# Pooled convolution as nine shift matmuls, gated expert sum on VectorE, and a new order of loads and groups

## The edit

- The pooled convolution stays with tokens on the partitions. Nine sums per tile (first row, all, last row, by first column, all, last column) are multiplied by their nine coefficients per channel, and nine PE products with 128x128 shift matrices accumulate in PSUM what used to be 25 additions; the result comes out by channel, and ACT adds the bias. POOL handles the border rows (`edge`), DVE the whole sum (`mid`).
- The shift matrices and the coefficients spread over the partitions are made at the start.
- The gate's scaling and the addition of an expert's output are one DVE instruction per tile that reads PSUM; ACT's scaling and POOL's addition are gone.
- x of tiles 0 and 1 is first in SP's queue; the constants are issued from ACT's queue. W1 is staged in half of the buffer of tile 2 instead of tile 1; its load waits for nothing. The load of that half of tile 2 is the one that waits for group 0.
- The groups are 1, 1, 2, 2, 2 tiles. The table of stage times that lays down the order is updated.

```diff
-GROUP_TILES = (1, 2, 2, 2, 1)
+GROUP_TILES = (1, 1, 2, 2, 2)
...
+FIRST, ALL, LAST = 0, 1, 2
+EDGES = slice(0, 3, 2)
+
+EDGE_TERMS = [(a, b) for a in (FIRST, LAST) for b in (FIRST, ALL, LAST)]
+MID_TERMS = [(ALL, b) for b in (FIRST, ALL, LAST)]
...
-STAGE_TILE, STAGE_ROW = 1, POOL // 2
+STAGE_TILE, STAGE_ROW = 2, POOL // 2
...
+        early = [(ident[:, :], ident_d), (cw[:, :, :], conv_w), (cls_col[:, :], cls_col_d),
+                 (cls_h[:, 0, :], cls_row[0, 0, :].partition_broadcast(P))]
+        consts = [(wp, w_proj), (wf, w_filt), (pe_mats, pe_mats_d.rearrange("p (a b) -> p a b", a=4)),
+                  (cb[:, :], conv_b), (wg[:, :], w_gate), (iota[:, :], iota_d), (ln_gc[:, :], ln_g), (ln_bc[:, :], ln_b)]
...
-                    eng.wait_ge(S["stat_transposed"], 3 * (t - XBUFS + 1))
+                    eng.wait_ge(S["mid_steps"], MID_STEPS * (t - XBUFS + 1))
...
-            for dst, src in consts:
-                eng.dma_start(dst, src).then_inc(S["consts_loaded"], 16)
-            load_rows(0, LOAD_ORDER)
-            for dst, src in mixer_w:
-                eng.dma_start(dst, src).then_inc(S["mixer_loaded"], 16)
-            for t in range(1, XBUFS):
+            for t in range(STAGE_TILE):
                 load_rows(t, LOAD_ORDER)
 
-            eng.wait_ge(S["stat_transposed"], 3 * (STAGE_TILE + 1))
             for e in range(NE):
                 eng.dma_start(w1_stage[:, e, :], w1[:, e, :]).then_inc(w1_loaded[e], 16)
                 eng.dma_start(w2s[:, e, :, :], w2[:, e, :, :]).then_inc(w2_loaded[e], 16)
             for dst, src in out_w:
                 eng.dma_start(dst, src).then_inc(S["out_w_loaded"], 16)
-            load_rows(XBUFS, LOAD_ORDER)
-            load_rows(XBUFS + STAGE_TILE, [r for r in LOAD_ORDER if r < STAGE_ROW])
+            load_rows(STAGE_TILE, [r for r in LOAD_ORDER if r < STAGE_ROW])
 
             eng.wait_ge(S["ffn1_done"], PAIRS * NE)
             eng.wait_ge(S["w1_hi_ready"], NE)
             eng.wait_ge(S["w1_lo_ready"], NE)
-            load_rows(XBUFS + STAGE_TILE, [r for r in LOAD_ORDER if r >= STAGE_ROW])
-            for t in range(XBUFS + STAGE_TILE + 1, TILES):
+            load_rows(STAGE_TILE, [r for r in LOAD_ORDER if r >= STAGE_ROW])
+            for t in range(STAGE_TILE + 1, TILES):
...
+        def edge(eng, t, n):
+
+            b, use, s, v = t % XBUFS, t // XBUFS + 1, S["edge_steps"], EDGE_STEPS * t
+            rows = cols[:, b, 0:POOL:POOL - 1, :, :]
+            if n == 0:
+                eng.wait_ge(x_row[b][0], XROW * use)
+                eng.wait_ge(x_row[b][POOL - 1], XROW * use)
+                eng.tensor_tensor(rows[:, :, 1:4, :], rows[:, :, 1:4, :], rows[:, :, 4:7, :], ALU.add).then_inc(s, 1)
+                return
+            eng.wait_ge(s, v + n)
+            if n == 1:
+                eng.tensor_tensor(rows[:, :, 2:4, :], rows[:, :, 2:4, :], rows[:, :, 0:8:7, :], ALU.add).then_inc(s, 1)
+            elif n < 4:
+                eng.tensor_tensor(rows[:, :, 1, :], rows[:, :, 1, :], rows[:, :, n, :], ALU.add).then_inc(s, 1)
+            elif n == 4:
+
+                if t == 0:
+                    eng.wait_ge(S["coef_ready"], 1)
+                wait(eng, S["conv_edge_done"], t - 1)
+                eng.tensor_tensor(terms[:, t % 2, EDGES, EDGES, :], rows[:, :, 0:8:7, :], coef[:, EDGES, EDGES, :],
+                                  ALU.mult).then_inc(s, 1)
+            elif n == 5:
+                eng.tensor_tensor(terms[:, t % 2, EDGES, ALL, :], rows[:, :, 1, :], coef[:, EDGES, ALL, :],
+                                  ALU.mult).then_inc(s, 1)
+            elif n == 6:
+                eng.tensor_tensor(rows[:, 0, 0:2, :], rows[:, 0, 0:2, :], rows[:, 1, 0:2, :], ALU.add).then_inc(s, 1)
+            elif n == 7:
+                eng.tensor_tensor(rows[:, 0, 7, :], rows[:, 0, 7, :], rows[:, 1, 7, :], ALU.add).then_inc(s, 1)
+
+        def mid(eng, t):
+
+            b, use, s, v = t % XBUFS, t // XBUFS + 1, S["mid_steps"], MID_STEPS * t
+            row, ends = cols[:, b, 1, :, :], cols[:, b, 0, :, :]
+            eng.wait_ge(row_sum[b][ROW_ADDS - 1], use)
+            eng.tensor_tensor(row[:, 1:4, :], row[:, 1:4, :], row[:, 4:7, :], ALU.add).then_inc(s, 1)
+            eng.wait_ge(s, v + 1)
+            eng.tensor_tensor(row[:, 2:4, :], row[:, 2:4, :], row[:, 0:8:7, :], ALU.add).then_inc(s, 1)
+            for n in (2, 3):
+                eng.wait_ge(s, v + n)
+                eng.tensor_tensor(row[:, 1, :], row[:, 1, :], row[:, n, :], ALU.add).then_inc(s, 1)
+
+            eng.wait_ge(S["edge_steps"], EDGE_STEPS * (t + 1))
+            eng.wait_ge(s, v + 4)
+            eng.tensor_tensor(row[:, 0:2, :], row[:, 0:2, :], ends[:, 0:2, :], ALU.add).then_inc(s, 1)
+            eng.tensor_tensor(row[:, 7, :], row[:, 7, :], ends[:, 7, :], ALU.add).then_inc(s, 1)
+            eng.wait_ge(s, v + 6)
+
+            wait(eng, S["conv_done"], t - 1)
+            eng.tensor_tensor(terms[:, t % 2, ALL, 0:2, :], row[:, 0:2, :], coef[:, ALL, 0:2, :], ALU.mult).then_inc(s, 1)
+            eng.tensor_tensor(terms[:, t % 2, ALL, LAST, :], row[:, 7, :], coef[:, ALL, LAST, :], ALU.mult).then_inc(s, 1)
...
-            def add_columns(t, j, c):
-
-                b, r = t % XBUFS, STAT_ROW[j]
-                done = COL_ADDS * (3 * t + STAT_ORDER.index(j)) + c
-                if c > 0:
-                    eng.wait_ge(S["col_sums"], done)
-                elif j == 1:
-                    eng.wait_ge(row_sum[b][ROW_ADDS - 1], t // XBUFS + 1)
-                else:
-                    eng.wait_ge(x_row[b][r], XROW * (t // XBUFS + 1))
-                lo, n = ((4, 3), (2, 1), (3, 1))[c]
-                dst, src = xb[:, b, r, CH:(1 + n) * CH], xb[:, b, r, lo * CH:(lo + n) * CH]
-                eng.tensor_tensor(dst, dst, src, ALU.add).then_inc(S["col_sums"], 1)
+            def shift_matrices():
+
+                s = S["mats_steps"]
+
+                def in_image(a, b):
+                    return mats[:, a, b, :].rearrange("p (m q) -> p m q", q=T)
+
+                def in_row(b):
+                    return mats[:, :, b, :].rearrange("p a (n j) -> p a n j", j=NWIN)
+
+                eng.wait_ge(S["early_loaded"], EARLY)
+                eng.tensor_copy(mats[:, ALL, ALL, :], ident[:, :]).then_inc(s, 1)
+                e, last = ident[:, :].rearrange("p (m q) -> p m q", q=T), T - NWIN
+                eng.tensor_tensor(in_image(FIRST, ALL)[:, :, 0:last], e[:, :, NWIN:T], e[:, :, 0:last],
+                                  ALU.subtract).then_inc(s, 1)
+                eng.tensor_scalar(in_image(FIRST, ALL)[:, :, last:T], e[:, :, last:T], -1.0, None, ALU.mult).then_inc(s, 1)
+                eng.tensor_tensor(in_image(LAST, ALL)[:, :, NWIN:T], e[:, :, 0:last], e[:, :, NWIN:T],
+                                  ALU.subtract).then_inc(s, 1)
+                eng.tensor_scalar(in_image(LAST, ALL)[:, :, 0:NWIN], e[:, :, 0:NWIN], -1.0, None, ALU.mult).then_inc(s, 1)
+                eng.wait_ge(s, 5)
+                w, last = in_row(ALL), NWIN - 1
+                eng.tensor_tensor(in_row(FIRST)[:, :, :, 0:last], w[:, :, :, 1:NWIN], w[:, :, :, 0:last],
+                                  ALU.subtract).then_inc(s, 1)
+                eng.tensor_scalar(in_row(FIRST)[:, :, :, last], w[:, :, :, last], -1.0, None, ALU.mult).then_inc(s, 1)
+                eng.tensor_tensor(in_row(LAST)[:, :, :, 1:NWIN], w[:, :, :, 0:last], w[:, :, :, 1:NWIN],
+                                  ALU.subtract).then_inc(s, 1)
+                eng.tensor_scalar(in_row(LAST)[:, :, :, 0], w[:, :, :, 0], -1.0, None, ALU.mult).then_inc(s, 1)
...
-                if stage == "add":
-                    eng.wait_ge(S["expert_scaled"], NE * g + k + 1)
-                    if k == 0:
-                        eng.wait_ge(S["base_ready"], g + 1)
-
-                    wait(eng, S["ffn_added"], NE * g + k)
-                    eng.tensor_tensor(acc[:, g % 2, 0:nt], acc[:, g % 2, 0:nt], scaled[:, k % 2, 0:nt, :], ALU.add)\
-                        .then_inc(S["ffn_added"], 1)
...
-                if stage == "stat_T":
-                    place, t = STAT_ORDER.index(k), g
-                    eng.wait_ge(S["col_sums"], COL_ADDS * (3 * t + place + 1))
-
-                    wait(eng, S["stat_copied"], 3 * t + place)
-                    for n in range(3):
-                        a = STAT_COL[n] * CH
-                        last = nc.tensor.transpose(bank[STAT_BANK][:, n * P:(n + 1) * P],
-                                                   xb[:, t % XBUFS, STAT_ROW[k], a:a + CH], ident[:, :])
-                    last.then_inc(S["stat_transposed"], 1)
+                if stage == "coef_bcast":
+                    eng.wait_ge(S["fills"], 2)
+                    eng.wait_ge(S["coef_spread"], 1)
+                    for a in range(3):
+                        last = mm(bank[COEF_BANKS[a]][:, 0:3 * CH], ones, coef_diag[:, a, :, :].rearrange("p b c -> p (b c)"))
```

(117 more changed lines are left out.)

147 lines of the change are left out of this document (55 added, 92 removed).

## What the kernel has to compute

```python
# x: (128, 64, 64, 128) f32
y = depthwise_conv3x3(x, conv_w, padding=1) + conv_b
y = sum_over_8x8_windows(y) / 64                 # 64 tokens per image
h = concat([cls_tok, y.reshape(b, 64, 128)], axis=1)
h = h + attn(layernorm(h))     # projection to 4 parts, then 3 causal long convolutions (FFT), each gated by a part
h = h + ffn(layernorm(h))

def ffn(x):                                      # 8 experts, 128 -> 512 -> 128
    xn = layer_norm(x, ln_g, ln_b)
    top_p, top_i = top_k(softmax(xn @ Wg), 2)
    conf = top_p / top_p.sum(-1)
    o = gelu(xn @ W1[e] + b1[e]) @ W2[e] + b2[e] # for all experts e
    combined = sum(conf_k * o[top_i_k])
    return layer_norm(x + combined, out_g, out_b)
```

## Baseline

| | before |
|---|---|
| median of 3 runs (lowest to highest) | 296.19 us (292.12 to 298.95) |
| the profiled execution: its time, span of its slowest core (core 3) | 293.82 us, 291.2 us |
| spans of the eight cores | 283.3 to 291.2 us |
| PE, DVE, POOL, ACT busy over the span | 221.3, 186.5, 174.4, 118.8 us |
| read from HBM | 39.11 MB |
| row sums on DVE / on POOL, 128x1024, mean of one | 1345 ns (24) / 2383 ns (16) |
| column sums on POOL, 72 | 53.2 us |
| scaling by the gate on ACT, 64 / copies of the transposed sums on ACT, 24 | 20.5 us / 11.9 us |
| transposes of sums on PE, 72 of 128x128 | 15.3 us |
| pooled convolution of the fourth group ready / of the last | 202.2 us / 220.7 us |

### Profiler output for the unedited kernel

How to read it: one execution, slowest core, us unless ns; L and a number is a source line. 1 busy time by engine, 2 the same in 40 slices (tenths; PEclk the granted TensorE clock), 3 DMA queues, 4 the chain that set the end, 5 groups by cost and what they waited for, 6 DMA issues and landing times.

```text
span 291.2 us, 4689 instructions; the slowest of 8 cores (283.3 to 291.2 us)
## 1 busy us (share of the span) xinstructions
PE 221.3 (76%) x1573; PEld 197.9 (68%) x1573; DVE 186.5 (64%) x518; ACT 118.8 (41%) x324; POOL 174.4 (60%) x210
## 2 busy tenths in 40 slices
PE   0586075777697859945988888765999999999990
PEld 0266073667596748625976887754799989989990
DVE  0216997269994787999955989999997234331000
ACT  0240011013765511232537436525335865576760
POOL 3269767946857683995898869936711551214423
PEclk9999665959669977995899999798799999999996
DMA  5999999999869988999999930000000001000000
GB/s 104 200 242 234 235 239 241 244 241 214 292 134 256 263 225 211 244 245 245 248 249 259 250 85 2 1 0 2 19 0 2 0 1 20 2 1 2 18 1 9
DMA packets 15384, 39.94 MB, mean 137 GB/s; under 512 B 2784, under 2 KB 4864, under 8 KB 15360
## 3 DMA queue, kind: packets, MB, share of 16 engines
q1 hardware_dynamic: 14144, 39.11, 55.9%
q10 hardware_dynamic: 1216, 0.53, 0.9%
HBM read 39.11 MB, written 0.53 MB: 136 GB/s over the span
## 4 chain that ended last, share of the span: by engine, by line
PE 29%; DVE 21%; SPq 17%; DMA 14%; POOL 7%; issue 5%; ACT 5%; ACTq 1%; POOLq 0%; DVEq 0%
PE bank L666 28%; DMA xb<-in_x 14%; SPq L510 10%; DVE pooled L1090 9%; DVE xb L553 4%; POOL xb L595 3%; ACT hid L837 3%; DVE prod L1165 2%; SPq L524 2%; SPq L515 2%; SPq L525 2%; DVE prod L1157 1%; POOL ot L578 1%; ACTq L975 1%; SPq L518 1%
## 5 line engine op out<-in xcount | busy, mean ns | idle before, releaser
L837 ACT ACTIVATE hid<-bank,b1s 128x256 f32<-128x256 f32 (+2 forms) x160 | 58.0, 434 | 50.3 <-PE bank L666 46.0
L666 PE MATMUL bank<-w2s,hid 128*128 128x128 f32 x512 | 68.1, 283 | 0.2 <-ACT scaled L837 0.2
L1090 DVE SCALAR_TENSOR_TENSOR pooled<-stat,coef,pooled 128x252 f32<-128x252 f32 (+5 forms) x115 | 66.9, 641 | 0.0
L666 PEld LDWEIGHTS bank<-w2s,hid 128*128 128x128 f32 x512 | 63.6, 198 | 1.7 <-issue 1.5
L595 POOL TENSOR_TENSOR xb<-xb 128x128 f32<-128x128 f32 (+1 forms) x72 | 53.2, 745 | 9.1 <-DMA xb<-in_x 3.8
L652 POOL TENSOR_TENSOR acc<-acc,scaled 128x256 f32<-128x256 f32 (+1 forms) x40 | 25.7, 642 | 51.2 <-ACT scaled L837 50.0
L553 POOL TENSOR_TENSOR xb<-xb 128x1024 f32<-128x1024 f32 x16 | 38.1, 2383 | 18.3 <-DMA xb<-in_x 10.4
L666 PE MATMUL bank<-xn_hi,w_hi 128*128 128x256 f32 (+1 forms) x128 | 40.8, 319 | 6.3 <-DVE xn_lo L1183 4.6
L553 DVE TENSOR_TENSOR xb<-xb 128x1024 f32<-128x1024 f32 x24 | 32.2, 1345 | 15.4 <-DMA xb<-in_x 14.1
L666 PE MATMUL bank<-xn_lo,w_hi 128*128 128x256 f32 (+1 forms) x128 | 37.4, 292 | 0.0
L666 PE MATMUL bank<-xn_hi,w_lo 128*128 128x256 f32 (+1 forms) x128 | 37.4, 292 | 0.0
(11 more groups left out here) (129 smaller groups left out, 314.7 us busy)
## 6 DMA issues: line engine op xcount, KB each, us to landing
xb<-in_x SPq DMA_DIRECT2D x64, 512.0 KB, 19.7
xb<-in_w SPq DMA_DIRECT2D x8, 256.0 KB, 7.4
w2s<-in_w SPq DMA_DIRECT2D x8, 256.0 KB, 7.5
out_dram<-ot ACTq DMA_DIRECT2D x6, 64.0 KB, 2.2
hid<-in_w_proj SPq DMA_DIRECT2D x1, 256.0 KB, 3.2
hid<-in_pe_mats SPq DMA_DIRECT2D x1, 256.0 KB, 4.9
hid<-in_w_filt SPq DMA_DIRECT2D x1, 192.0 KB, 4.1
dft_sb<-in_dft SPq DMA_DIRECT2D x1, 128.0 KB, 15.7
```

The lines of the kernel that those rows point to most:

```text
L666: return nc.tensor.matmul(o, lhsT, rhs, start=start, stop=stop)
L837: return nc.scalar.activation(o, i, f, **kw)
L1090: V.scalar_tensor_tensor(out=dst, in0=src, scalar=coef[:, a, b:b + 1], in1=dst, op0=ALU.mult, op1=ALU.add).then_inc(s, 1)
```

## Expected

Nearly full DVE was taken to delay groups behind the loads, PE filling only the last stretch. Loads end near 170 us, last experts start near 200; 30 and 9 give 240, plus 15 waits and 3 device time: 257 us, range 241 to 276.

## Measured

The kernel now needs 15.6% more time.

| | before | after |
|---|---|---|
| median (lowest to highest), 10 runs each | 293.92 us (292.12 to 298.95) | 339.99 us (338.85 to 356.0) |
| ratio, with its 95% interval | | 1.156 (1.151 to 1.162) |
| the profiled execution: its time, span of its slowest core | 293.82 us, 291.2 us | 341.0 us, 339.2 us (core 6) |
| PE, DVE, POOL, ACT busy | 221.3, 186.5, 174.4, 118.8 us | 236.3, 198.0, 161.9, 93.1 us |

The change made the kernel 46 us slower.

What follows compares the result with a forecast made beforehand.

Steps and rivals of the forecast that it cites:

- The loads would end near 170 us, with a hole of 8 us at group 0: Loads of x: start some 3 us earlier, half of tile 2 waits 8 us for group 0's experts, end near 170 us.
- The wait would cost only its own length: Load queue at group 0: the forecast counted only an 8 us hole in the loads for this wait.
- DVE would fall from 186.5 to about 158 us: DVE's busy time: loses 66.9 us of channel-wise additions, gains 22 us of whole-window work and 17 us of gating sum.
- the whole-window sums and products: DVE's whole-window sums and scaling: some 2.7 us a tile, 22 us in all, from a 1345 ns addition of 1024 elements.
- POOL's border sums and products: POOL's border-row work in the pooled convolution: about what its column sums had cost, 53.2 us.
- PE was to stay at about 220 us: PE's busy time: 72 transposes exchanged for 72 products, staying at about 220 us.
- The gating sum would cost 17 us of DVE, and little besides: Gate scaling and expert addition on DVE: 64 additions of about 0.27 us, 17 us.
- 15 us for waits in the fixed order: Allowance of 15 us for waits in the engines' fixed order, the gating sum now standing behind DVE's row sums.
- The mixer of two tiles would take 20 us once DVE is free: Last two tiles after the loads: 8 us for sums and products, 20 for the mixer; experts start near 200 us.
- A two-tile group fills PE for about 30 us at the end, and the norm and store take 9: Kernel's end: the last two-tile group's experts fill PE about 30 us, then 9 us for last norm and store; 240 us.
- The strongest way to the other side: Load hole of 25 us, PE's banks waiting for DVE's gating sums, groups 46 us apart: 300 us; slower by over 2% 0.04.

## Looking back

### Why the prediction was wrong

I forecast 257 us (241 to 276), and the kernel took 339.99 us, 46 more than before. The main cause is the new order of the loads together with the engine order that was laid down around it. The arithmetic of before with the new loads alone took 336.8 us in the one run whose cores all had about the same clock, 44 us over the kernel before; the new arithmetic and groups with the loads of before took 303 to 306 us, 34 us or more under the changed kernel. Taken apart on the new arithmetic, in steps: the constants ahead of x gave 9 us (331.0), or, the other way, the staged load's wait out of loads and engine order gave 12 (327.9), both together 21 (319.2), and x of tile 2 ahead of the weights, again in loads and engine order, another 12 (307.0). (The three kernels without the wait keep no lo part of W1: the hi part is read in its place, with the same count and shapes of products.) What then remains is 15 us over the kernel before (291.9 beside it), and it falls to the arithmetic by elimination.

**The loads would end near 170 us, with a hole of 8 us at group 0.** This step failed, and it is the largest. The hole was 48 us (66 to 114 us, 13 GB/s) and the loads ended at 217 us. The last of group 0's first expert products, for which SP waits, ended at 114.2 us; before it had ended at 101.1 us. Before, SP went on only at 108.4 us, when the last lo part of W1 was made. So the wait ended just 6 us later than before. What differs is how much may be loaded ahead of it: before it was all of tiles 0 to 3 and half of tile 4, and now only two tiles and a half, which were in at 66 us. Two tiles are 8.4 MB, 35 us at the 239 GB/s of before (an estimate). I took over the old waiting time to the new place of the wait. SP's wait for group 0 in the kernel before:

```profile
SPq L533 <- POOL w_lo L636: 19.2, 1, 19.2
```

and its waits in the changed kernel, this one in the middle, the others for a free buffer of x:

```profile
SPq L498 <- DVE terms L571: 40.9, 3, 21.2
SPq L514 <- POOL w_lo L684: 36.4, 1, 36.4
SPq L498 <- PE bank L706: 21.7, 1, 21.7
```

In the changed kernel the 36.4 us is put down to W1's lo parts on GpSimd, but the last of these ended at 92.4 us, and SP went on at 114.25 us: the true releaser was PE's product. Group 0 is late by its constants for one: issued from another queue beside the loads of x, they landed at 35.6 us, not at 10.3. With them ahead of x again, group 0's experts had their inputs at 78.9 us instead of 92.2. The Trainium skill, in "DMA: Bandwidth & Descriptors", section "Queues, rings and completion order", says that an engine takes turns between its queues packet by packet; the trace agrees in that 1.15 MB of the ACT queue and 7.33 MB of SP's moved side by side in the first 40 us.

**The wait would cost only its own length.** This was not said, but the sum assumed it. With the wait gone and the engine order kept, and W1 in memory of its own, the core at full clock at the end still spanned 330.6 us, against 333.3 to 339.2: loads ran on to 110 us and stopped for 30 us because DVE had not released a buffer. The order laid down beforehand places most of the sums of tile 2 behind the gating sums of group 0's experts, whether the data are there or not (terms of tile 2 done at 141.2 us, before that change at 149.2). With the engine order made anew as well, the kernel took 327.9 us and had these terms at 122.8 us.

**DVE would fall from 186.5 to about 158 us.** It rose to 198.0. The term mis-sized is the whole-window sums and products: 58.2 us (the seven groups of lines added up), not 22. I had scaled a 1024-element addition down, but these small instructions are stretched beside GpSimd. Changed kernel, 56 to 62 us:

```profile
57.64 1.26 POOL L541 TENSOR_TENSOR terms<-xb,coef 128x512 f32<-128x512 f32 x1
57.74 1.44 DVE L570 TENSOR_TENSOR terms<-xb,coef 128x256 f32<-128x256 f32 x1
58.86 2.52 POOL L585 TENSOR_TENSOR xb<-xb 128x1024 f32<-128x1024 f32 x1
59.10 2.42 DVE L571 TENSOR_TENSOR terms<-xb,coef 128x128 f32<-128x128 f32 x1
```

Each DVE instruction starts just after one of GpSimd and ends just after it (59.18 against 58.90 us, 61.52 against 61.38). The same 128x128 product takes 284 ns at its shortest and 2423 at its longest:

```profile
L571 DVE TENSOR_TENSOR terms<-xb,coef x8: 284/1882/2423, 59.1 to 262.2; 128x128 f32<-128x128 f32 x8
```

The Trainium skill, in "SBUF — State Buffer", section "SBUF: two separate sides", states that a DVE instruction with two SBUF inputs and a GpSimd instruction that reads SBUF exclude each other for a whole instruction. By that rule a short DVE instruction can take as long as GpSimd's; the trace agrees (2.42 beside 2.52 us).

POOL and PE were put too low in the same way. POOL's border sums and products were to cost about the 53.2 us of the old column sums, and the seven groups of lines add up to 69.3 us, so POOL fell only from 174.4 to 161.9 us. PE was to stay at about 220 us and rose to 236.3: the 72 shift products show as 144 matmul records and 26.9 us, where the 72 transposes had taken 15.3 us in 72 records.

**The gating sum would cost 17 us of DVE, and little besides.** The busy time was about right (20.1 us), the rest was not. Put alone into the kernel before, it made it 8.8 us slower (300.7 against 291.9 us). I had named its waits for PE and counted them into 15 us for waits in the fixed order. The waits are there, 33.5 us in the changed kernel, but 23.7 us of them fall behind 250 us, where PE is full and DVE can wait. What the trace with the gating sum alone points to is the work at a place where DVE had no room: the fourth group's experts had their inputs 9 us later (238.6 against 229.5 us), with DVE busy 28.0 of 29 us from 176 to 205 us, while the groups in front were not late. In the kernel before, ACT and POOL did this work. No run parts the work from its waits.

**The mixer of two tiles would take 20 us once DVE is free.** From pooled result to experts' input it took 39.6, 47.5 and 31.8 us in the three two-tile groups of the changed kernel (169.8 to 209.4, 215.6 to 263.2, 264.4 to 296.1), and it had not taken 20 before either: 38.5, 35.0 and 27.7 us (from 90.0, 146.0 and 201.7). DVE was busy 78.3 of 103 us from 114 to 217 us and never came free as the forecast wanted; what else held the mixer was not isolated.

**A two-tile group fills PE for about 30 us at the end, and the norm and store take 9.** This held: 296 to 330 us, and 9 us to the end of the span.

**The strongest way to the other side**, a hole of 25 us and groups 46 us apart, had the hole right as a mechanism, at 300 us and with a chance of 4% for slower; PE waiting for DVE's gating sums, its other half, stands nowhere among PE's waits. The hole was twice that, and the experts' inputs of the two-tile groups came 84, 54 and 33 us after those of the group in front. A look at which loads stand ahead of the wait would have raised the chance of slower. The new groups of 1, 1, 2, 2, 2 are not the cause: with the loads of before they were no slower than 1, 2, 2, 2, 1 (303.3 against 309.3 us, the lowest of each). How the last 15 us divide between the gating sum (8.8 alone on the kernel before) and the stretched small sums was not isolated.

### What to carry to other kernels

When a change moves a wait in a queue of loads, count the bytes that may still go ahead of it, and set the time they take against the time at which the wait ends: the hole is about that difference, not the old one. A wait that a precomputed instruction order was built around can go on costing time after it is removed, until the order is made anew; test both. Work moved to an engine costs what it delays there, not what it saves elsewhere: 20 us of gating sums on DVE came with 9 us more in all, and the traces put them where DVE was full ahead of the fourth group, not where it waited longest.

### What I had not expected of the hardware

Short VectorE instructions with both inputs in SBUF took up to 8.5 times their shortest time beside GpSimd (284 to 2423 ns for 128x128), so that the eight small instructions per tile came to 7.3 us (58.2 us for 8 tiles) where 2.7 were counted. In the kernel before the same kind of instruction, the 128x128 sum after the filter product, already ranged from 277 to 2286 ns; its mean rose from 453 to 616 ns with the change.
